# Maxima of gathered neighbour rows: row halves elementwise in place of strided reductions

**Profiler page.** One profiled execution on the slowest core, in us unless ns is written; L12 is line 12 of the kernel. 1 busy time (PEld: TensorE's weight loads), 2 busy tenths in 40 slices (PEclk: granted clock), 3 DMA queues, 4 the chain that ended last, 5 costly groups with the idle time before them and its releaser, 6 DMA issues. The chain is left out here.

```text
span 4554.6 us, 139632 instructions
## 1 busy us (share of the span) xinstructions
PE 3223.6 (71%) x55988; PEld 2949.1 (65%) x55988; DVE 3749.7 (82%) x10303; ACT 2929.1 (64%) x6970; POOL 2580.5 (57%) x2564
## 2 busy tenths in 40 slices
PE   1111443278866987598868887698759875999797
PEld 1111222178866887488757877688758865988797
DVE  5666786699979998899888998899889968776666
ACT  4443332267766877677766776687767756677675
POOL 0013777657774777567755777477756776774000
PEclk9999555589987999799988998799979997999899
DMA  5556775556565666566655656566646544553221
GB/s 186 181 189 207 239 218 164 181 162 212 189 200 163 207 197 200 151 196 201 195 163 164 215 181 202 159 213 196 200 148 196 163 143 131 153 167 115 65 79 31
DMA packets 365761, 788.21 MB, mean 173 GB/s; under 512 B 95137, under 2 KB 180786, under 8 KB 365106
## 3 DMA queue, kind: packets, MB, share of 16 engines
q1 hardware_dynamic: 236082, 424.25, 29.2%
q0 software_dynamic: 129024, 354.98, 25.7%
HBM read 625.22 MB, written 153.76 MB: 171 GB/s over the span
## 5 line engine op out<-in xcount | busy, mean ns | idle before, releaser
L567 POOL DMA_INDIRECT gath<-table,sidx x2176 | 2186.7, 1005 | 1104.8 <-issue 622.2
L1227 ACT ACTIVATE rb<-srcb,kd 128x512 bf16<-128x512 f32 x2048 | 1424.7, 718 | 713.9 <-DVE gt L801 643.9
L1071 PE MATMUL acc<-val,gt 128*128 128x130 bf16 x24576 | 1673.7, 226 | 76.8 <-DVE gt L801 61.1
L1071 PEld LDWEIGHTS acc<-val,gt 128*128 128x128 bf16 x24576 | 1531.1, 100 | 150.4 <-DVE gt L801 78.1
L679 DVE TENSOR_REDUCE part<-gath 128x128 f32<-128x768 f32 (+6 forms) x768 | 1074.2, 1401 | 87.9 <-DMA gath<-table,sidx 87.9
L801 DVE TENSOR_TENSOR gt<-rb,maskq 128x512 bf16<-128x512 bf16 x2048 | 839.8, 418 | 230.3 <-PE acc L1071 161.6
L1087 PE MATMUL macc<-val,maskq 128*128 128x65 bf16 x24576 | 855.2, 195 | 67.6 <-issue 51.1
L1087 PEld LDWEIGHTS macc<-val,maskq 128*128 128x128 bf16 x24576 | 819.1, 99 | 74.2 <-issue 71.5
L980 PE MATMUL tps<-identb,mask_h 128*128 128x128 bf16 x2048 | 197.2, 253 | 468.7 <-ACT mask_h L1143 468.6
L980 PEld LDWEIGHTS tps<-identb,mask_h 128*128 128x128 bf16 x2048 | 149.7, 114 | 503.2 <-ACT mask_h L1143 485.5
L546 POOL DMA_INDIRECT idxs_d<-stage,ranku x128 | 130.4, 1019 | 352.9 <-DVE ranku L662 314.2
(11 more groups left out here) (157 smaller groups left out, 4025.4 us busy)
## 6 DMA issues: line engine op xcount, KB each, us to landing
adj_h<-adj SPq DMA_DIRECT2D x256, 512.0 KB
maskT_d<-mT SPq DMA_DIRECT2D x128, 512.0 KB
maskq<-maskT_d SPq DMA_DIRECT2D x128, 512.0 KB
gath<-table,sidx POOLq DMA_INDIRECT x2176
table<-outq SPq DMA_DIRECT2D x64, 512.0 KB, 3.3
srcb<-src_d SPq DMA_DIRECT2D x128, 256.0 KB
hpl<-rows_d SPq DMA_DIRECT2D x128, 130.0 KB, 2.3
hq<-rows_d SPq DMA_DIRECT2D x32, 520.0 KB
```

The lines of the kernel that those rows point to most:

```text
L567: pool.indirect_dma_start(out=gath[g][:, i, :], out_offset=None, in_=table_h[0:2 * (k // NT + 1) * ROWS], in_offset=at(sidx[k % 6][:, firs ...
L1071: ins = mm(o, gt[n % D][:, t * P:(t + 1) * P], val[:, jt * H + h, part, :], start=(jt == 0 and part == 0 and t % 2 == 0), stop=(jt == NT - ...
L1227: a.activation(rb[n % DR][:], srcb[h % 2][:], ACT.Relu, bias=kd[b % 2][:, jt, h:h + 1], scale=BIG).then_inc(relu_ok, 1)
```

**Timings so far.**

| what | value |
|---|---|
| measured time, median of 3 runs | 4562.43 us (4562.18 to 4563.98) |
| profiled execution, time and span | 4556.2 us, span 4554.6 us |
| VectorE (DVE) busy | 3749.7 us, 82% |
| TensorE (PE) busy | 3223.6 us, 71% |
| ScalarE (ACT) busy | 2929.1 us, 64% |
| GpSimd (POOL) busy | 2580.5 us, 57% |
| L679, the strided reductions, 768 of them | 1074.2 us, mean 1401 ns |
| L567, the gathers, 2176 of them | 2186.7 us, mean 1005 ns |
| first and last reduction (L679) | 419.0 and 4162.8 us |

**Task.**

```python
# layer 0, B=8, N=2048, C=256; x (8,2048,256) f32, adj (8,2048,2048) int32, density 0.0078
h = relu(layernorm(x))
pri = -arange(N); scores = where(adj != 0, pri, -inf)
vals, idx = top_k(scores, 25)             # the 25 lowest-numbered neighbours
feats = h[idx]; feats = where(valid, feats, -inf)
agg = feats.max(axis=2)                   # over the neighbours
agg = where(degree <= 25, maximum(agg, 0), agg)
x = x + relu(concat([h, agg]) @ W0 + b0)
# layer 1: typed graph attention, 4 heads of 64, over the same adj
h = relu(layernorm(x)); p = h @ W[head]
w = leaky_relu(e_src[i] + e_dst[j]) where adj == 1, masked elsewhere
dst = softmax(w) @ p + bias
x = x + layernorm(relu(dst) + p) * gamma + beta
```

**Change tried.**

`take_max` is called twice for each group, with `half` 0 and 1. Before, each call reduced one half of the columns over all `n` gathered rows, with the row axis as the innermost one. Now the first call takes the maximum of the first `n // 2` rows with the last `n // 2`, in place; the second call waits for it, folds what is left in the same way down to two rows, and writes their maximum to `part`. Each call still raises `red_ok` once. `link` makes VectorE wait for the instruction's end before the next one starts.

```diff
                         dve.wait_ge(g_in[g], gathered(k, g) * 16)
-                    c = slice(half * P, (half + 1) * P)
-                    v.tensor_reduce(part[:, g, c], gath[g][:, 0:n, c].rearrange("p s c -> p c s"), AX_X, ALU.max)\
-                     .then_inc(red_ok, 1)
+                    got, left, done = gath[g], n - n // 2, 2 * (k * NR + g)
+                    if half == 0:
+                        v.tensor_tensor(got[:, 0:n // 2, :], got[:, 0:n // 2, :], got[:, left:n, :], ALU.max).then_inc(red_ok, 1)
+                    else:
+                        dve.wait_ge(red_ok, done + 1)
+                        while left > 2:
+                            pairs = left // 2
+                            link(v.tensor_tensor(got[:, 0:pairs, :], got[:, 0:pairs, :], got[:, left - pairs:left, :], ALU.max))
+                            left -= pairs
+                        v.tensor_tensor(part[:, g, :], got[:, 0, :], got[:, 1, :], ALU.max).then_inc(red_ok, 1)
```

**Predicted.** The prediction took VectorE to bound the kernel from 900 us on. Going from 30.4 to 28 us a tile over 85 steps, plus about 2 us off each of 23 last tiles, gave 205 + 45 = 250 us: 4305 us, range 4205 to 4420.

**Outcome.** The kernel now needs 1.4% less time.

The kernel after the change takes 4494.72 us (4484.72 to 4505.51), against 4562.31 us before: a ratio of 0.9855, 95% interval 0.9828 to 0.9882. That is 68 us faster where about 250 us had been forecast, and outside the forecast range.

A forecast was written before the change was run, and what follows sets the result against it.

The forecast's parts named there:

- The cost of the two forms: On VectorE: strided reductions cost 1074 us at 1.9 ns an element; contiguous maxima 639 us at 1.1 ns an output.
- No gain for the first tiles: Between 400 and 900 us GpSimd fills about 480 us, so the first 16 to 20 tiles gain nothing.
- the mean step: Over 85 loaded steps: 30.4 us a tile falls to 28, with VectorE needing 27.2 and GpSimd 26.2; 205 us.
- The GpSimd waits that were read as slack: GpSimd waits for the maxima 349 us in 2400; that slack would be nearly used up after the change.
- its way to a slower kernel: Two-input VectorE passes lengthen each GpSimd transfer by a fifth to 1.57 us; 31.4 us a tile, about 4690 us; slower 0.03.
- The last tiles: At the kernel's end, about 2 us off each of the 23 last tiles, where TensorE also fills up: 45 us.
- TensorE's place: The prediction named TensorE only for the 23 last tiles, where it also fills up, with about 2 us off each.

**Why the prediction was wrong.**

The direction was right; the size was off nearly fourfold: 68 us measured against about 250.

- **The cost of the two forms: right.** Strided reductions at 1.9 ns an element, 1074 us, were to become contiguous maxima of 1.1 ns an output, 639 us. The trace after has 643 us, and VectorE's busy time fell by 410 us, for the 400 forecast. The Trainium skill, on the page "VectorE: DVE Perf Modes", section "Rules for kernel authors", calls `tensor_reduce` the slowest operation of VectorE on a hot path and advises to restructure; as to VectorE's own time, the trace agrees.
- **No gain for the first tiles: right.** GpSimd was said to fill that stretch, and the first batch's steps took 374 us before and 373 after. (Its share was put a little high, at 480 of the 500 us from 400 to 900: 353.5 us of records and 370 times 0.30 us of issue are 465.)
- **The step that failed: the mean step.** The prediction took all loaded steps, one for each tile, as alike, 30.4 us each, gave VectorE 27.2 us and GpSimd 26.2 us a step after the change, and settled at 28, as if GpSimd's waits for VectorE could be used up anywhere. No such step exists. In a batch of 16 tiles, four steps (those of tiles 2 to 5, in which the attention part goes over to the next batch) took 161 us together and the twelve others 329. The GpSimd waits that were read as slack, 349 us in 2400, lay for the most part in the four: 60 us there against 14 us in the twelve, in the fifth of the eight batches. The gather buffers are one tile deep, so GpSimd can't work ahead in those four. In the twelve it had 14 us of 329 to give, whatever VectorE saved.
- **What the runs showed in its place, and the main cause.** GpSimd, and not VectorE, sets the time of the twelve steps after the change. Its transfers run back to back through the twelve steps (0.3 us of waiting in 321), and these steps shortened by 8 us a batch instead of the 2.4 us each, 29 in all, that were forecast. The first six of them did gain, 160 to 149 us, but the six around the batch's end grew from 169 to 172, as GpSimd came late there. With the new maxima in the four steps alone the kernel was 1.1% faster than before (4497.0 us), with them in the twelve alone 0.2% (4542.0 us), although the twelve carry three quarters of the VectorE saving. With a sixth of the gathers left out the kernel after the change fell by a further 187 us, to 4307.9 us, at the same VectorE work: the six steps around the batch's end then took 153 us, and the six before them stayed at 150.
- **A term of the sum that was missing: the transfers got longer.** The prediction had this only as its way to a slower kernel, at a fifth more a transfer. It was 1.5% on the mean gather, 1005 to 1020 ns, and 49 us on GpSimd's busy time over the run. In the twelve steps of the fifth batch GpSimd lost 13.5 us of waiting, but its records took 3.7 us more although three fewer fell into the stretch (240 in 247.3 us for 243 in 243.6), and its issue time 1.7 us more: 328.5 - 13.5 + 3.7 + 1.7 = 320.4 us, against 320.6 measured. Over 243 records the growth from 1.00 to 1.03 us each is 7 us. With the folds left out, so that each group takes only the maximum of its first two rows, a gather took 999 ns; with the new maxima only in the twelve steps, where GpSimd is busiest, 1033 ns.
- **The last tiles: wrong.** 45 us were expected from the last 23 tiles, and none came: the last batch of 16 took 434 us before and 436 after. With a sixth of the gathers left out it takes 403 us, so GpSimd holds it as well. That VectorE was only 78% busy there (339 of 434 us) was visible before. The batches beside the full ones gained little too: 5 us in the second and 3 in the seventh, against 12 to 17 in each of the four between.
- **TensorE's place was underrated.** Even with fewer gathers, the twelve steps stop at 303 us, with TensorE busy 280 us of them. In that state the change is worth 108 us, still less than half of the 250 forecast. So GpSimd's limit alone does not explain the whole of the miss. The first six of the twelve steps took 149 us after the change, 150 with fewer gathers and 147 with the folds left out: neither GpSimd nor VectorE sets their pace then. That it is TensorE (busy 140 of 149 us) is read from its busy time; no run took work from it.
- **A wait that the prediction did not have.** In the longest of the twelve steps, 36 us before and 37 after, ScalarE waits for a load of scores, 10.6 us before and 12.9 after in the fifth batch. SyncE issues this load behind another one, which waits for lists that GpSimd writes after its gathers. So a late GpSimd also stops ScalarE, and TensorE with it. What this wait costs by itself no run isolates.
- **A slip in the sum.** 4562 - 250 is 4312 and not 4305 us; nothing hangs on it.

How a two-input pass holds a transfer up can be seen in the timeline of the kernel after (start us, length us). It depends on which of the two starts first:

```profile
2017.34 0.95 DVE L680 TENSOR_TENSOR gath<-gath 128x768 f32<-128x768 f32 x1
2017.38 1.75 POOL L567 DMA_INDIRECT gath<-table,sidx  x1 [0.31 <-issue]
...
3180.55 0.95 POOL L567 DMA_INDIRECT gath<-table,sidx  x1 [0.30 <-issue]
3180.58 0.96 DVE L680 TENSOR_TENSOR gath<-gath 128x768 f32<-128x768 f32 x1
```

The transfer that starts just behind the pass takes 1.75 us, 0.80 us more than the usual 0.95; the one that starts just ahead of it takes 0.95. The strided reduction, which has one input, does not do this, as the kernel before shows:

```profile
1690.22 1.49 DVE L679 TENSOR_REDUCE part<-gath 128x128 f32<-128x768 f32 x1
1690.24 0.95 POOL L567 DMA_INDIRECT gath<-table,sidx  x1 [0.30 <-issue]
```

The whole traces say the same. After the change 146 gathers start while a first pass (L680) has over 0.2 us still to run; they average 1.24 us and end 0.82 us after the pass (median). Before it 416 gathers start in this way within a reduction, and average 0.95 us. The Trainium skill, page "SBUF — State Buffer", section "SBUF: two separate sides", says that VectorE and GpSimd share one pair of ports under an exclusive lock, which whoever starts first holds for its whole instruction, and counts VectorE passes with two SBUF inputs among those that take it, against a GpSimd operation that reads SBUF. The order of the starts and the difference between the two forms agree with that. That it is this port, and not something else that the two engines share, no run isolates. The new maxima are not the only such passes: before the change the 244 gathers that start with over 0.2 us of a pass of the attention part (L801, two inputs) still to run average 1.13 us, while the 72 that start so within a `MAX8` (L615, one input) average 0.95.

**What to carry to other kernels.**

When an engine sheds work in a pipeline with unlike steps, split the cycle at its repeating pattern first and read each stretch by itself: which engine waits there, and how long. What the engine next in line waits in a stretch, and not its mean over the run, is the most that a faster engine can win there, and a buffer one tile deep carries little slack from one stretch to the next. Count for the engine next in line both its instructions and the issue time between them (here 0.30 us beside each 1.0 us): in the twelve steps GpSimd was busy 77% of the time, and full. Look also at what is queued behind its work, since another engine may wait for that.

**What the runs showed that was not expected.**

- Work taken from VectorE can come back on GpSimd: contiguous two-input maxima left a gather at 1000 ns where they replaced the reductions in the four steps in which GpSimd waits, and made it 1033 ns where they did so in the twelve in which it is busy. Over the kernel after the change, the gathers that overlap one of these maxima averaged 1.08 us and the others 0.99 us; before it, those that overlap a strided reduction averaged 1.00 us and the rest 1.01. These means are worked out from the records' starts and lengths.
- Both kernels were nearer to GpSimd's limit than their busy shares (57% and 59%) say: a sixth fewer gathers was worth 3.0% even before the change, twice the change itself.
